# The order of the buffer declarations in a graph layer: large buffers first, small ones behind them

## The edit

The declarations of the SBUF buffers are put in another order. Names, shapes and types are the same, and nothing else of the kernel changes.

```diff
-        ident = sb("ident", [P, P], F32)
         w1_hi = sb("w1_hi", [P, KC, HIDDEN], F32R)
         w1_lo = sb("w1_lo", [P, KC, HIDDEN], F32R)
         w2_hi = sb("w2_hi", [P, HC, FEAT], F32R)
         w2_lo = sb("w2_lo", [P, HC, FEAT], F32R)
-        b1_col = sb("b1_col", [P, HC], F32)
-        b2_row = sb("b2_row", [P, FEAT], F32)
-        eps = sb("eps", [P, 1], F32)
 
         hold = sb("hold", [P, HOLD, TILES, FEAT], F32)
-        ends_same = sb("ends_same", [1, EROWS], F32)
-        carry = sb("carry", [EROWS, 1], F32)
...
-        take = sb("take", [P, GROUPS, 2 * TILES], I32)
-        put = sb("put", [P, GROUPS, TILES], I32)
-        inv_deg = sb("inv_deg", [P, GROUPS, TILES], F32)
-
         xi = sb("xi", [P, 2, TILES, FEAT], F32)
         xj = sb("xj", [P, 2, TILES, FEAT], F32)
         xt_hi = sb("xt_hi", [P, 2, KC, GROUP], F32R)
...
         same = sb("same", [P, 2, GROUP], BF16)
         sums = sb("sums", [P, MC, GROUP], F32)
+
+        node = sb("node", [P, SLOTS, NODE_ROWS, FEAT], F32)
+
+        ident = sb("ident", [P, P], F32)
+        b2_row = sb("b2_row", [P, FEAT], F32)
+        b1_col = sb("b1_col", [P, HC], F32)
+        eps = sb("eps", [P, 1], F32)
+        ends_same = sb("ends_same", [1, EROWS], F32)
+        carry = sb("carry", [EROWS, 1], F32)
+        take = sb("take", [P, GROUPS, 2 * TILES], I32)
+        put = sb("put", [P, GROUPS, TILES], I32)
+        inv_deg = sb("inv_deg", [P, GROUPS, TILES], F32)
         e_stats = sb("e_stats", [P, 2, TILES, 3], F32)
         e_std = sb("e_std", [P, 2, TILES], F32)
         e_rstd = sb("e_rstd", [P, GROUPS, TILES], F32)
         e_shift = sb("e_shift", [P, GROUPS, TILES], F32)
-
-        node = sb("node", [P, SLOTS, NODE_ROWS, FEAT], F32)
         n_stats = sb("n_stats", [P, SLOTS, NODE_ROWS, 3], F32)
```

## The computation

```python
x_i = x[tgt]
x_j = x[src]
feat = jnp.concatenate([x_i, x_j - x_i], axis=-1)
h = jax.nn.relu(feat @ W1 + b1)          # 512 -> 512
msg = h @ W2 + b2                        # 512 -> 256
out = jax.ops.segment_sum(msg, tgt, num_segments=num_nodes)
deg = jax.ops.segment_sum(jnp.ones((msg.shape[0], 1)), tgt, num_segments=num_nodes)
x = _layernorm(x + out / (deg + 1e-08))
```

## The kernel as it stood

| | before |
|---|---|
| time, median of 3 runs | 1017.41 us (1016.7 to 1020.44) |
| profiled execution, its own time | 1017.7 us |
| span in the profile | 1015.9 us |
| TensorE matmuls (PE) busy | 960.7 us, 95% |
| VectorE (DVE) / ScalarE (ACT) / GpSimd (POOL) busy | 720.0 / 631.9 / 686.2 us |
| DMA moved | 181.04 MB |

### Profiler output for the unedited kernel

One profiled execution on the slowest core, in us unless ns is written; L12 is line 12 of the kernel. 1 busy time (PEld: TensorE's weight loads), 2 busy tenths in 40 slices (PEclk: granted clock), 3 DMA queues, 4 the chain that ended last, 5 costly groups with the idle time before them and its releaser, 6 DMA issues. The chain is left out here.

```text
span 1015.9 us, 14146 instructions
## 1 busy us (share of the span) xinstructions
PE 960.7 (95%) x4715; PEld 787.0 (77%) x4715; DVE 720.0 (71%) x1335; ACT 631.9 (62%) x1234; POOL 686.2 (68%) x711
## 2 busy tenths in 40 slices
PE   2689999999999999999999999999999999999990
PEld 1578888888888888878888888888888888888880
DVE  5779889889889889866666566565665666656652
ACT  3877777777777777765555555555555555555552
POOL 6557657666566666567777777777777777777624
PEclk9899999999999999999999999999999999999995
DMA  7999899899988988822222332333333333333211
GB/s 233 306 333 305 308 302 314 294 305 302 316 297 311 312 291 303 286 75 73 77 84 84 97 88 90 97 96 92 102 95 94 103 96 97 100 102 98 87 35 51
DMA packets 65557, 181.04 MB, mean 178 GB/s; under 512 B 14245, under 2 KB 22074, under 8 KB 65484
## 3 DMA queue, kind: packets, MB, share of 16 engines
q1 hardware_dynamic: 35416, 108.99, 30.4%
q0 software_dynamic: 28224, 69.34, 23.0%
q10 hardware_dynamic: 1844, 1.81, 0.6%
HBM read 110.91 MB, written 76.94 MB: 185 GB/s over the span
## 5 line engine op out<-in xcount | busy, mean ns | idle before, releaser
L535 PE MATMUL l<-xt_hi,w_hi 128*128 128x512 f32 (+1 forms) x784 | 327.9, 418 | 0.9 <-DVE h_lo L712 0.9
L537 PE MATMUL l<-xt_lo,w_hi 128*128 128x512 f32 (+1 forms) x784 | 311.4, 397 | 0.0
L539 PE MATMUL l<-xt_hi,w_lo 128*128 128x512 f32 (+1 forms) x784 | 308.4, 393 | 0.0
L432 ACT ACTIVATE h_hi<-l,b_col 128x512 fp32r<-128x512 f32 x196 | 134.6, 687 | 268.9 <-PE l L539 268.3
L712 DVE TENSOR_TENSOR h_lo<-l,h_hi 128x512 fp32r<-128x512 f32 x196 | 135.3, 690 | 196.6 <-ACT l L433 196.6
L338 POOL DMA_INDIRECT out_dram<-hold,put x196 | 201.8, 1029 | 80.7 <-issue 54.2
L331 POOL DMA_INDIRECT xi<-in_x_dram,take x196 | 192.5, 982 | 84.4 <-issue 43.9
L331 POOL DMA_INDIRECT xj<-in_x_dram,take x196 | 191.0, 975 | 53.8 <-issue 47.8
L413 ACT ACTIVATE node<-node,n_shift,n_rstd 128x256 f32<-128x256 f32 x294 | 155.1, 594 | 47.7 <-DVE n_shift L648 47.7
L539 PEld LDWEIGHTS l<-xt_hi,w_lo 128*128 128x128 f32 x784 | 148.1, 189 | 35.9
L535 PEld LDWEIGHTS l<-xt_hi,w_hi 128*128 128x128 f32 x784 | 148.8, 190 | 28.9 <-DVE h_lo L712 1.5
(11 more groups left out here) (72 smaller groups left out, 890.5 us busy)
## 6 DMA issues: line engine op xcount, KB each, us to landing
node<-in_x_dram SPq DMA_DIRECT2D x97, 512.0 KB, 6.1
out_dram<-node SPq DMA_DIRECT2D x97, 512.0 KB, 4.4
same<-same_dram SPq DMA_DIRECT2D x49, 128.0 KB, 3.3
xi<-in_x_dram,take POOLq DMA_INDIRECT x196, 3.3
xj<-in_x_dram,take POOLq DMA_INDIRECT x196, 3.0
out_dram<-hold,put POOLq DMA_INDIRECT x196, 2.4
hold<-in_L_gnn_W_dram ACTq DMA_DIRECT2D x1, 1024.0 KB, 12.2
hold<-in_L_gnn_W_dram ACTq DMA_DIRECT2D x1, 512.0 KB, 16.7
```

Source lines behind the costliest of these rows:

```text
L432: nc.scalar.activation(h_hi[:, c], l1[:, c % 2], ACT.Relu, bias=b1_col[:, c:c + 1])
L535: nc.tensor.matmul(l1[:, c % 2, cut], w1_hi[:, k, cols], xt_hi[:, par, k, cut], start=(k == 0), stop=False)
L537: nc.tensor.matmul(l1[:, c % 2, cut], w1_hi[:, k, cols], xt_lo[:, par, k, cut], start=False, stop=False)
L539: last = nc.tensor.matmul(l1[:, c % 2, cut], w1_lo[:, k, cols], xt_hi[:, par, k, cut], start=False, stop=(k == KC - 1))
```

## Forecast, written ahead of the run

TensorE was taken to set the pace from 100 to about 990 us. From 1017.4 us, about 1 came off for transfers landing sooner and 0 for operand reads, giving 1016 us, in a range from 1006 to 1021.

## Timing with the edit

Change in run time: -0.29%.

The kernel with the new order takes 1016.14 us (median of 20 runs, 1012.83 to 1019.02) against 1019.56 us before (also 20 runs) in the same comparison: a ratio of 0.9971, 95% interval 0.9962 to 0.9979. It is faster, by 0.29%.

The account below looks back on a forecast made before the run.

Parts of the forecast that it names:

- The operand reads: TensorE's matmuls, 3528 making 823 us: 8 us back if unaligned operands cost 1%, counted 0, with some chance kept.
- an even pace on every operand: Matmul starts 0.24 and 0.23 us apart, in both buffer halves; read as nothing pointing to addresses.
- That TensorE alone sets the pace of the scatter stage: TensorE sets the pace from 100 to about 990 us; in the scatter stage busy 269.20 of 270.00 us.
- Landing of transfers: Transfers of 1 and 4 KB per partition may land sooner: gain 0 to 3 us, about 1 in the sum.
- behind VectorE's split: In the 75 us from 25 us on, TensorE idle 11.5 us, most of it 10.9 us behind this split.
- That the DMA traffic doesn't slow TensorE: Same instruction rate in both stages, 993 in 200 us and 1330 in 270, at DMA 0.89 and 0.29.
- The strongest way to end slower: Same 1024-byte phase makes TensorE, ScalarE and VectorE reads collide: 0.002 us per matmul, adds 7, gives 1024 us; slower: 0.08.
- That all large buffers now begin on a multiple of 1024: By declared sizes, hold began 26,132 bytes in and xi, xt_hi, h_hi, node were off too; now all on one.

## Afterwards

### Why the time came out in the range, and which steps were wrong

The forecast was 1016 us, with a difference within 0.5% as the likeliest; measured were 1016.14 us and a ratio of 0.9971 (0.9962 to 0.9979). The time agrees, but the way to it was wrong in several steps. That the level fits is in part luck. Two errors nearly cancelled, a gain that was left out and a give-back that was not seen. And the sum started from a median of three, 1017.41 us, where twenty runs gave 1019.56: the forecast fall was about 1 us, the measured one 3.4.

A step, below, is the work on one group of 512 edges: 72 matmuls with the weights and 24 transposes on TensorE. In the first 20 steps (fill) all nodes are streamed through as well; in the rest (scatter) finished rows are written over the output.

- **The main cause of the gain: matmuls follow each other closer when the moving operand and the weights lie at the same offset in 512 bytes.** Before, the operands lay 224 and the weights 640 bytes past a multiple of 1024; the new order happens to put both at 128. A fill step went from 19.42 to 19.15 us, and 0.26 of these 0.27 us lie in the 72 matmuls. In the kernel before, moving the four operand buffers alone to the weights' offset gave 19.11 us and 1014.74 us in all. In the changed kernel, moving them 128 bytes away from the weights took the step back to 19.37 us, and moving everything by 32 bytes together changed nothing (19.15 us).
- **The operand reads, counted as 0, were the mis-sized term.** The prediction priced them at 8 us if unaligned operands cost 1%, and then counted nothing because the rows showed "an even pace on every operand". An even pace shows no outlier; it does not show that the pace is the best to be had. The 72 matmuls of a step took 0.26 us less, 3.6 ns or 1.5% each, and 18 fill steps 5.0 us less. Over 26 scatter steps it would have been another 7.0.
- **That TensorE alone sets the pace of the scatter stage held only before.** GpSimd was close behind: of 510 us there it waited 11.0 us for TensorE. With the faster matmuls that wait went, and the order of starts between VectorE and GpSimd shifted. A scatter or gather that GpSimd starts during VectorE's residual add (1.22 us) stands still until the add ends: a scatter took 2.05 us instead of 1.02, and from 450 to 960 us 25 issues were held up, by some 18 us, where it had been 9 and some 4 us. The next rows of xj then come late (TensorE waited 7.4 us for them, 0.4 before), and every second step or so took about 19.9 us. The scatter steps gave back the 7.0 us and 2.6 more. With the add cut to a quarter in the changed kernel, which leaves out three quarters of that stage's residual rows, all scatter steps were 19.15 us and the time 1005.01 us; the same cut in the kernel before left 1018.22 of 1018.96 us. In the Trainium skill, the page "SBUF — State Buffer", section "SBUF: two separate sides", describes a port pair that VectorE and GpSimd share as an exclusive lock, held for the whole instruction, and counts VectorE operations with two SBUF inputs among its takers, against a GpSimd operation that reads SBUF. The add has two, the issues take their row numbers from put and take in SBUF, and the 2.05 us agree with such a lock. In the other order the trace doesn't agree, as an add that started 0.21 us into a scatter took its usual 1.22 us and was not blocked.
- **Landing of transfers, 1 us in the sum,** was not seen in the runs. The stretch up to TensorE's first transposes of sums went from 75.3 to 75.0 us, but the same addresses gave 75.3 and 76.5 us, or 75.0 and 75.9, in kernels that differ only behind it. Of TensorE's 11.5 us idle in the 75 us from 25 us on, 9.5 were behind VectorE's split, not 10.9, which is the whole run's figure. That the DMA traffic doesn't slow TensorE held: the step was 19.42 us before at a DMA share of 0.89 and at 0.29.
- **The strongest way to end slower had its sign wrong.** It said that large buffers on the same phase hold each other up, at 0.002 us per matmul. For TensorE's own two operands the same phase is the fast case.
- **That all large buffers now begin on a multiple of 1024** was taken from the sizes and is not so: in the compiled program they begin 128 past one. It does not matter for the step, which was 19.15 us with operands and weights both at 0, at 128 and at 160 past one.

Open: how the distance acts. The trace has weight loads running under the matmuls (busy 164.01 us of 200 in which the matmuls were busy throughout), so weights and moving operands are read at the same time; that these reads are in conflict is not shown. A distance of 256 was not tried, and the 0.04 us between 19.15 and 19.11 is not explained. In the Trainium skill, the page "SBUF — State Buffer", section "A bandwidth-pool intuition that's wrong (but worth ruling out)", has a second, independent read port for weight loads. These runs show a step that differs by 1.4% with the distance of the two operands, and the measurement decides.

### What to carry to other kernels

When TensorE is busy all the time, look at the spacing of its starts and at where moving operands and weights lie against each other: with equal offsets in 512 bytes a step of 72 matmuls took 19.15 us instead of 19.42. Look up the addresses in the compiled program; the order of declarations does not tell them. Before a gain on the bounding engine is counted, add up the next engine's time over the same stretch, and judge a layout by its steps in each stage: two layouts here, the changed one and the one before with its moving operands 32 bytes further on, had the same total within 0.3 us and quite different steps.

### What the runs showed that was not expected

- Neither a multiple of 64 nor one of 1024 mattered for the matmuls: 19.36 us a step with operands on a multiple of 64, 19.15 with operands and weights both 32 past one.
- Distances of 32, 96 and 128 bytes cost nearly the same, 19.36 to 19.42 us against 19.11 to 19.15.
- A slower TensorE can give the same time: steps of 19.36 us without give-back took 1015.89 us, steps of 19.15 us with it 1016.14.
- VectorE's residual add took 1.22 us with or without a collision, while GpSimd's scatter lost 1.03 us in one. A scatter 0.05 us behind the add's start was held up, one 0.21 us ahead of it was not. With the add cut to a quarter the changed kernel was 11.1 us faster.
